# Padding rows written two pairs sooner, a deeper first-layer pipeline, and the addition of grouped results cut into tiles in a transformer layer with routed experts

## The diff under test

It does four things. The zeros of the spare rows at the end of `grouped_x` (1792 KB) are stored at the start, beside the other early loads; the zeros and destinations behind each expert's tokens go out in two lots of four experts, ahead of the duplicates of the third last pair and of the weights `w1`, and no longer ahead of the last pair's duplicate (the table `tab_end` that they need is written first among the tables). In the dense units `down` runs two units behind `up`, where it was one, and the results of the first dense batch are taken one unit later. `combine` works on one 256-wide tile at a time, 16 tiles spread over the units 6 to 14, in place of six whole batches behind six units. GpSimd adds the batches 1 and 3, and the loads and stores wait for whichever engine added a batch.

```diff
+        POOL_ADDS = (1, 3)
+        PIECES = [(r, t) for r in range(NS) if r not in POOL_ADDS for t in range(NT)]
+        PIECES_AT = {6: (1, 1), 7: (1, 1), 8: (0, 1), 9: (1, 1), 10: (1, 1), 11: (1, 1), 12: (0, 1), 13: (1, 1), 14: (1, 1)}
-        COMBINE_AT = {(0, 6): 0, (0, 7): 1, (1, 1): 2, (1, 3): 3, (1, 4): 4, (1, 6): 5}
...
             sp.wait_ge(pad_set, 1)
+            sp.wait_ge(const_set, 9)
+            zeros = mask[:, 0:D]
+            sp.dma_start(xs[NE * REGION:NROWS, 0:D].rearrange("(s p) d -> p s d", p=P),
+                         zeros.unsqueeze(1).broadcast_to([P, SPARE_ROWS // P, D])).then_inc(d_pad, 16)
...
+            def pad(experts):
+                sp.wait_ge(tab_step, 1)
+                sp.wait_ge(pad_set, 2)
+                for e in experts:
+                    end = sp.value_load(tab_end[0:1, e:e + 1], min_val=e * REGION, max_val=e * REGION + NS * SEQ)
+                    sp.dma_start(xs[bass.ds(end, GB), 0:D]..., zeros...).then_inc(d_pad, 16)
+                    sp.dma_start(xs[bass.ds(end, GB), D:D + 1]..., pad_route[:, 2 * e:2 * e + 2]...).then_inc(d_pad, 16)
-            for pair in range(2, NPAIR * NB - 2):
+            for pair in range(2, NPAIR * NB - 3):
                 duplicate(pair)
+            pad(range(0, NE // 2))
+            duplicate(NPAIR * NB - 3)
+            pad(range(NE // 2, NE))
             sp.wait_ge(z_ready, NPAIR * (NB - 1) + HALF)
...
             duplicate(NPAIR * NB - 2)
-            (the zeros of the spare rows, and of all eight experts, after sp.wait_ge(tab_step, TAB))
             duplicate(NPAIR * NB - 1)
...
+            def wait_added(r):
+                if r in POOL_ADDS:
+                    sp.wait_ge(pool_used, POOL_ADDS.index(r) + 1)
+                else:
+                    sp.wait_ge(got_used, len([i for i in range(r + 1) if i not in POOL_ADDS]))
             for r in range(NS):
-                sp.wait_ge(got_used, r + 1)
+                wait_added(r)
                 if r + 2 < NS:
                     load_results(r + 2)
                 store_result(r)
...
+            for n, r in enumerate(POOL_ADDS):                                  # GpSimd
+                pool.wait_ge(d_got[r % 2], 32 * (r // 2 + 1))
+                for t in range(NT):
+                    first, second = (got[r % 2][:, (k * NT + t) * D:(k * NT + t + 1) * D] for k in range(2))
+                    pool.tensor_tensor(first, first, second, ALU.add).then_inc(pool_sum, 1)
+                    pool.wait_ge(pool_sum, 11 * n + 3 * t + 1)
+                    pool.tensor_scalar(first, first, tok_w[:, r, t:t + 1], 1.0, ALU.mult, ALU.mult).then_inc(pool_sum, 1)
+                    pool.wait_ge(pool_sum, 11 * n + 3 * t + 2)
+                    last = pool.tensor_tensor(x_tiles(r, t, 1), first, x_tiles(r, t, 1), ALU.add)
+                    last.then_inc(pool_used if t == NT - 1 else pool_sum, 1)
...
-            def combine(r):                                                    # VectorE
+            def combine(r, t):
                 dve.wait_ge(d_got[r % 2], 32 * (r // 2 + 1))
-                (one add of 1024 columns, then four multiply-adds of 256)
+                first, second = (got[r % 2][:, (k * NT + t) * D:(k * NT + t + 1) * D] for k in range(2))
+                dve.tensor_tensor(first, first, second, ALU.add).then_inc(got_sum, 1)
+                dve.wait_ge(got_sum, PIECES.index((r, t)) + 1)
+                last = dve.scalar_tensor_tensor(x_tiles(r, t, 1), first, tok_w[:, r, t:t + 1], x_tiles(r, t, 1), ALU.mult, ALU.add)
+                if t == NT - 1:
+                    last.then_inc(got_used, 1)
...
                     dve.tensor_tensor(h_sel[e % 2], h_sb[e % 2], mask_bank[e % 2][:, :], ALU.mult)
-                    if m > 0 and e == 0:
+                    if m > 0 and e == 1:
                         result(m - 1, (0, 1))
+                    for piece in itertools.islice(pieces, PIECES_AT.get(n, (0, 0))[0]):
+                        combine(*piece)
                     dve.wait_ge(h_hi_ready, n + 1)
                     dve.tensor_tensor(h_lo[e % 2], h_sel[e % 2], h_hi[e % 2].bitcast(F32), ALU.subtract)
-                    if m > 0 and e == 0:
+                    if m > 0 and e == 1:
                         result(m - 1, (2, 3))
-                    if (m, e) in COMBINE_AT:
-                        combine(COMBINE_AT[m, e])
+                    for piece in itertools.islice(pieces, PIECES_AT.get(n, (0, 0))[1]):
+                        combine(*piece)
...
                 up(n)                                                          # TensorE
                 mask_unit(n)
-                if n > 0:
-                    down(n - 1)
+                if n > 1:
+                    down(n - 2)
+            down(ND * NE - 2)
             down(ND * NE - 1)
```

More of the change, by code:

```diff
@@ L301, in build_layer @@
         got_sum, got_used = sem("got_sum"), sem("got_used")
+        pool_sum, pool_used = sem("pool_sum"), sem("pool_used")
         up_ready, h_ready, mask_ready = sem("up_ready"), sem("h_ready"), sem("mask_ready")
@@ L382, in _ @@
                              free_route[:, 2 * i:2 * i + 2].unsqueeze(2), allow_slow_non_contiguous=True).then_inc(d_pad, 16)
-            for pair in range(2, NPAIR * NB - 2):
+            def pad(experts):
[3 more added lines that the diff above has]
+                    end = sp.value_load(tab_end[0:1, e:e + 1], min_val=e * REGION, max_val=e * REGION + NS * SEQ)
+                    sp.dma_start(xs[bass.ds(end, GB), 0:D].rearrange("(s p) d -> p s d", p=P),
+                                 zeros.unsqueeze(1).broadcast_to([P, 2, D])).then_inc(d_pad, 16)
+                    sp.dma_start(xs[bass.ds(end, GB), D:D + 1].rearrange("(s p) d -> p s d", p=P),
+                                 pad_route[:, 2 * e:2 * e + 2].unsqueeze(2),
+                                 allow_slow_non_contiguous=True).then_inc(d_pad, 16)
+            for pair in range(2, NPAIR * NB - 3):
                 duplicate(pair)
+            pad(range(0, NE // 2))
+            duplicate(NPAIR * NB - 3)
+            pad(range(NE // 2, NE))
             sp.wait_ge(z_ready, NPAIR * (NB - 1) + HALF)
@@ L390, in _ @@
             duplicate(NPAIR * NB - 2)
[L393 to L404, removed]
             duplicate(NPAIR * NB - 1)
@@ L451, in store_result @@
                              x_tiles(b, 0, NT).rearrange("p (t d) -> p t d", t=NT)).then_inc(d_out, 16)
+            def wait_added(r):
[3 more added lines that the diff above has]
+                    sp.wait_ge(got_used, len([i for i in range(r + 1) if i not in POOL_ADDS]))
             def load_results(r):
-                need(sp, got_used, r - 1)
                 for k in range(2):
@@ L1061, in block_tables @@
             def block_tables(part):
-                done = [(0, 5, 10, 15, TAB)[part]]
+                done = [(0, 6, 11, 16, TAB)[part]]
                 def link(ins):
@@ L1085, in block_tables @@
                     dve.wait_ge(d_scatter, 16 * 2 * NT * NS)
+                    link(dve.tensor_copy(tab_end, base[:, :]))
                     link(dve.scalar_tensor_tensor(number, expert, -float(REGION), base[:, :], ALU.mult, ALU.add))
@@ L1107, in block_tables @@
                     link(dve.tensor_copy(tab_exp, owner))
-                    link(dve.tensor_copy(tab_end, base[:, :]))
                     link(dve.tensor_scalar(hot[:, 0:1], channel, float(NE), None, ALU.subtract))
@@ L1234, in _ @@
                     route_head(NB - 1)
-            def combine(r):
-                parts = got[r % 2]
+            def combine(r, t):
                 dve.wait_ge(d_got[r % 2], 32 * (r // 2 + 1))
[L1241 to L1247, removed]
+                first, second = (got[r % 2][:, (k * NT + t) * D:(k * NT + t + 1) * D] for k in range(2))
+                dve.tensor_tensor(first, first, second, ALU.add).then_inc(got_sum, 1)
+                dve.wait_ge(got_sum, PIECES.index((r, t)) + 1)
+                last = dve.scalar_tensor_tensor(x_tiles(r, t, 1), first, tok_w[:, r, t:t + 1], x_tiles(r, t, 1),
+                                                ALU.mult, ALU.add)
+                if t == NT - 1:
+                    last.then_inc(got_used, 1)
+            pieces = iter(PIECES)
             def result(m, tiles):
```

## The computation

```python
x = x + attention(layernorm(x))          # 8 batches x 512 tokens x 256, 16 heads of 64, causal
xt = layernorm(x)                        # then the experts:
gates = softmax(xt @ gate_w)             # 8 experts, the best two of each token
h = gelu(einsum('nd,edh->enh', xt, w1) + b1)       # 256 -> 128
y = einsum('enh,ehd->end', h, w2) + b2             # 128 -> 256
out = einsum('end,ne,n->nd', y, sel, tok_w)        # sum of the two chosen, times the sum of their gates
x = x + out
```

## Where the time went without the edit

| | |
|---|---|
| median of 3 runs | 1066.3 us (1063.61 to 1067.28) |
| profiled execution: own time, span | 1065.12 us, 1063.4 us |
| busy: PE, DVE, ACT, POOL | 1018.3 (96%), 719.8 (68%), 775.9 (73%), 417.5 us (39%) |
| PE busy from 875 to 900, and 900 to 925 us; granted clock | 19.84 and 22.16 of 25 us; 0.93 and 0.86 |
| PE busy from 950 to 975 us (blocks) | 25.00 of 25 us |
| PE, DVE and POOL busy from 1025 to 1050 us (dense units) | 19.75, 20.67 and 0.00 of 25 us |
| waits of PE in the dense units for the low part of VectorE (L1580 and L1577) | 7.2 and 2.6 us |
| dense units: first `up`; last `down`; last addition | starts 997.59; 1057.37 for 1.69; 1059.10 for 1.66 us |

### One profiled run, no edit

The page is one execution under the profiler, slowest core; times in us unless marked ns, Lnnn a source line. Parts: engine busy times, 40 slices in busy tenths (PEclk is TensorE's granted clock), DMA queues, the critical chain, the costliest instruction groups (busy, mean ns, idle before and its releaser), DMA issues.

```text
span 1063.4 us, 19753 instructions
## 1 busy us (share of the span) xinstructions
PE 1018.3 (96%) x6352; PEld 805.4 (76%) x6352; DVE 719.8 (68%) x2233; ACT 775.9 (73%) x1991; POOL 417.5 (39%) x688
## 2 busy tenths in 40 slices
PE   8999999999999999999999999999999997999986
PEld 4778777777777777777777777787777766799875
DVE  5766656767666767766766676676667685487676
ACT  5887878787787778777878686868787776556532
POOL 3333333332633364235422543335332535377700
PEclk9999999999999999999999999999999999899999
DMA  6511111111211112112111221112111248377366
GB/s 217 159 41 41 40 41 40 41 41 41 80 41 40 41 61 54 27 41 70 51 41 40 61 60 36 36 41 70 41 40 41 80 114 205 91 200 217 114 207 199
DMA packets 64053, 83.48 MB, mean 79 GB/s; under 512 B 19152, under 2 KB 51472, under 8 KB 63952
## 3 DMA queue, kind: packets, MB, share of 16 engines
q1 hardware_dynamic: 58672, 67.78, 24.6%
q0 software_dynamic: 5280, 14.45, 3.8%
HBM read 26.03 MB, written 22.58 MB: 46 GB/s over the span
## 4 chain that ended last, share of the span: by engine, by line
PE 69%; DVE 11%; ACT 5%; POOL 5%; issue 5%; DMA 2%; SPq 2%; POOLq 0%; DVEq 0%; ACTq 0%
PE aux_bank L1292 15%; PE kq_bank L1292 15%; PE sc_bank L1345 12%; PE z_bank L1377 11%; PE pt_bank L1359 11%; POOL token_y L597 4%; DVE s_sb L914 3%; ACT pt_sb L664 2%; DVE q_stk L903 2%; ACT s_sb L652 1%; POOL s_sb L525 1%; PE aux_bank L1388 1%; PE aux_bank L1321 1%; DVE x_sb L1245 1%; PE sc_bank L1406 1%
## 5 line engine op out<-in xcount | busy, mean ns | idle before, releaser
L525 POOL TENSOR_SCALAR s_sb<-s_sb,row_inv 128x512 f32<-128x512 f32 x504 | 262.7, 539 | 509.0 <-DVE row_inv L923 507.8
L652 ACT ACTIVATE s_sb<-s_sb,neg_max 128x512 f32<-128x512 f32 (+3 forms) x512 | 282.1, 554 | 16.1 <-DVE neg_max L914 10.1
L914 DVE CUSTOM_DVE_ANT_0 s_sb<-sc_bank,mask 128x512 f32<-128x512 f32 (+3 forms) x512 | 220.3, 486 | 86.1 <-PE sc_bank L1345 85.7
L664 ACT ACTIVATE pt_sb<-pt_bank 128x512 f32<-128x512 f32 (+1 forms) x384 | 198.8, 518 | 54.9 <-PE pt_bank L1359 53.3
L1292 PE MATMUL kq_bank<-xnT,w_split 128*128 128x512 f32 x786 | 212.0, 405 | 2.9 <-DVE k_dup L893 2.0
L1359 PE MATMUL pt_bank<-ident,s_sb 128*128 128x128 f32 x1280 | 188.5, 278 | 15.8 <-ACT pt_sb L664 10.3
L1345 PEld LDWEIGHTS sc_bank<-k_dup,q_stk 128*128 128x128 f32 x1024 | 172.8, 190 | 29.8 <-issue 7.9
L1345 PE MATMUL sc_bank<-k_dup,q_stk 128*128 128x512 f32 (+3 forms) x1024 | 178.9, 317 | 5.3 <-issue 4.8
L1292 PEld LDWEIGHTS kq_bank<-xnT,w_split 128*128 128x128 f32 x786 | 138.3, 188 | 51.9 <-issue 13.0
L1359 PEld LDWEIGHTS pt_bank<-ident,s_sb 128*128 128x128 f32 x1280 | 139.8, 141 | 36.5 <-issue 23.1
L1377 PE MATMUL z_bank<-pt_sb,v_sb 128*64 128x512 f32 (+3 forms) x1024 | 167.0, 447 | 0.4 <-issue 0.4
(11 more groups left out here) (192 smaller groups left out, 1069.6 us busy)
## 6 DMA issues: line engine op xcount, KB each, us to landing
k_dup<-k_dup SPq DMA_DIRECT2D x128, 256.0 KB
xnT<-grouped_x SPq DMA_DIRECT2D x31, 256.0 KB
v_sb<-token_y SPq DMA_DIRECT2D x12, 512.0 KB, 5.6
x_sb<-x SPq DMA_DIRECT2D x8, 512.0 KB, 7.6
y<-x_sb SPq DMA_DIRECT2D x7, 512.0 KB, 6.4
v_sb<-w SPq DMA_DIRECT2D x8, 256.0 KB, 4.1
grouped_x<-mask SPq DMA_DIRECT2D x8, 256.0 KB, 4.3
grouped_x<-mask SPq DMA_DIRECT2D x1, 1792.0 KB, 10.6
```

The costliest lines, as they stand in the source:

```text
L525: last = pool.tensor_scalar(s, s, row_inv[:, head % 2, t:t + 1], 1.0, ALU.mult, ALU.mult)
L652: act.activation(s, s, ACT.Exp, bias=neg_max[:, head % 2, t:t + 1], scale=-1.0, accum_out=row_sum[:, head % 2, t:t + 1]).then_inc(exp_done, 1)
L664: act.activation(pt_sb[:, pair % 2, head % 2, at:at + width], pt_bank[n % 2][:, 0:width], ACT.Copy)\
L914: dve.tensor_tensor_reduce(out=s_sb[:, head % 2, S_AT[t]:S_AT[t] + n], in0=sc_bank[unit][:, at:at + n], in1=mask[:, SEQ - n:SEQ], scale=-S ...
```

## Expected

The prediction took TensorE to bound the kernel nearly everywhere; -5.5 + 1 + 1.5 = -3 us from the profiled 1065.1, -3.8 from the median, gave about 1062.5 us, range 1057.5 to 1067.5.

## Measured

The edit hardly moved the run time (+0.48%).

The changed kernel takes 1071.0 us (median of 5 runs, 1067.66 to 1072.66) against 1065.85 us before (1063.61 to 1067.28): a ratio of 1.0048, with a 95% interval of 1.0034 to 1.0063. The profiled execution took 1071.0 us, with a span of 1069.3 us and a mean granted clock of 0.992 of full speed.

The account below looks back on a forecast made before the run.

Parts of the forecast that it names:

- The dense units, forecast 1.5 us worse: Dense units: VectorE stands for loads of batches 0, 2 and 4; last low part near 1058.9 us against 1057.3.
- the price of the additions and loads on VectorE's path: Dense units: a tile costs 0.42 + 0.42 us, each load 5.6 us, walked from 1021.5 us.
- the way to slower: Dense units and start: GpSimd's batches run longer, batch 5's load 4 us late, third pair stalled 3 us: near 1069 us; slower 0.15.
- The store at the start, forecast 1 us: Start: the 1792 KB fill lands in about 10.6 us ahead of the third pair's duplicate; 1 us of PE waiting.
- The last pair, forecast 5.5 us better: Last pair's scores: duplicate issued some 6 us sooner, 4.81 us PE gap goes, ScalarE still waits about 2 us; 5.5 us gained.
- The 9.8 us are not won, merely moved: Dense units: two units behind should hide PE's 9.8 us wait for VectorE's low part, but the loads decide.

## Review

### Why the prediction was wrong

A gain to 1062.5 us was forecast, and 1071.0 came. **The main cause of the loss is in the dense units:** batches are added in an order in which each load, of about 5.5 us, is issued only when the batch before it in the same buffer has been added, and the next tile is wanted at once. VectorE waited 12.2 us for loads, TensorE 6.73 us at one place behind it, and the granted clock fell (mean 0.86 from 1025 to 1050 us). The dense changes alone, on the old padding, were as slow as the whole (1.0047, the whole 1.0048); the whole change with six buffers (and the sums in a scratch tile), where no load waits for an addition, took 1062.45 us, below the kernel before (0.9966, 0.9952 to 0.998). The second cause is the 1792 KB store at the start: with it moved into the middle of attention the kernel took 1066.62 us, for then the gain of the moved padding sets off most of the dense units' loss.

In the profiled executions the forecast misses by 8.9 us (3 us sooner was added up, the last additions came 5.9 us later), in two terms: 5.0 us for the store at the start and 4.4 us for the dense units, with 0.5 us the other way before the loads. Of the sum itself, 3 us off the profiled 1065.1 is 1062.1 us; the 1062.5 that was named lies 0.4 us above it, and no term of the sum gives the difference.

- **The dense units, forecast 1.5 us worse, were 5.9 us worse.** The mechanism was right: VectorE standing for the first load, then about 4 and 5 us for batches 2 and 4; measured 3.71, 3.30 and 4.92. The step that failed is the price of the additions and loads on VectorE's path, from which the end of the last low part was worked out as 1058.9 us; it ended at 1063.2. A tile was priced at 0.84 us, which is right where GpSimd is still (0.86 us from tile to tile; the batch's own add before had 1024 columns, so its rows alone don't give the price), but beside GpSimd a multiply-add took up to 0.85 instead of 0.48 us and an add up to 0.93 instead of 0.42: from batch 0's first tile to batch 5's that is 2.5 us. From a batch's last addition to the first tile of the next batch in its buffer it took 5.85 and 6.21 us, where 5.6 was priced: 0.9 us more. Batch 5 was waited for 0.27 us; the rest of the 4.3 us stays open. GpSimd's two batches, taken as 8 us each from other work, took 10.2 and 9.1 us. So batch 5 came late, which had been named as the way to slower, with 4 us; but VectorE was as late itself. The clock was left out: behind the 6.73 us stop of TensorE the granted clock was 0.50 for some 4 us.
- **The store at the start, forecast 1 us, cost 6.0 us in the trace.** This term was mis-sized sixfold, and about fourfold in three further traces with the same early store (3.6 to 4.0 us). The price had been guessed from the store's landing time of 10.6 us in another stretch; here the store stood behind 3 MB of inputs, the seven small stores behind it took 10.01 us to issue instead of 6.11, TensorE stood 3.30 us, and the scores behind it ran 2.58 instead of 1.38 us. With the store moved into the middle of attention the stall was gone and 4 of the 5 us came back (1066.62 us, ratio 1.0011).
- **The last pair, forecast 5.5 us better, gave 8.7 us there** (from 8.5 us behind at head 13 of the last batch, counted from 0, to 0.2 ahead at head 15), but 2.9 us had been lost just before it: the second lot of padding delayed the w1 loads by 10.2 us (872.76 against 862.60), of which 5.6 us is the lateness from the start, and ScalarE waited 4.59 us for them. The forecast had not followed what stands behind the padding in its new place, so it is in part luck that the two together, 5.8 us, come near its 5.5. 1.4 us more went between the last scores and the first block. In all the moved padding and its store came out even: the loads are issued at the same time, 1015.7 us, in both traces (1010.9 to 1015.7 us in three more with this early code). With the store out of the way the moved padding did win: the kernel with the store in the middle of attention is some 3.8 us faster than the one with the old padding and the new dense units (ratios 1.0011 and 1.0047, which leave some 2 us open).
- **"The 9.8 us are not won, merely moved" held** for the change as it stands: before, TensorE waited 9.8 us in the dense units for VectorE's low part; now it waits 3.1 us for the low part and 6.7 for the banks that VectorE empties. Going back to one unit of distance took 1072.9 us, so the second unit is not the harm. It does not win by itself either: with VectorE adding all batches in order and two units of distance 1066.87 us were measured (1.0009), and there cutting the additions into tiles costs VectorE some 3.4 us (four tiles 3.42 us, a whole batch 2.85).

Not settled: how much of the dense loss GpSimd's slowing of VectorE makes by itself. In the six-buffer kernel VectorE's instructions are stretched by 5.2 us in all, in the changed kernel by 3.0, and the six-buffer kernel is still faster than the one before; so the slowing alone does not make the loss.

### What to carry to other kernels

When work is handed to a second engine, follow the buffers, not the busy shares: a buffer that is loaded anew costs the additions of its batch plus one load, and an in-order engine that meets the next batch sooner than that stands with all its other work behind it. Here four more buffers, in space whose tenants were gone, took the kernel from 1071.0 to 1062.45 us. A large store moved to an "idle" place was paid for here in what is issued behind it (4 us of the loss came back when it moved on): look at the next transfer that an engine waits for in the new place, too.

### What was not expected of the hardware

GpSimd and VectorE slow each other. With GpSimd adding, VectorE's low part of 512 columns, both inputs in SBUF, took 1.25 us instead of 0.69 and its multiply-add 0.85 instead of 0.48; the mask, with one of its inputs in PSUM, stayed at 0.68 us. GpSimd's add of a tile took 0.72 to 1.18 us, VectorE's 0.42. The Trainium skill says so in "SBUF — State Buffer", "Who interferes with whom": a VectorE instruction with two SBUF inputs contends with a GpSimd instruction that reads SBUF, one with at most one SBUF input and outside the two-port modes does not. The trace agrees on both halves (0.48 to 0.85 us, and 0.68 us for the mask beside GpSimd's add).

Small stores took longer to issue on SyncE's queue behind a large one: seven stores of 1 KB took 10.01 us behind the 1792 KB store, and 5.92 us with that store elsewhere. That is 4.1 of the 5.5 us by which the duplicate behind them was later (46.91 instead of 41.37 us); 1.4 us is the issue of the large store itself. The scores that need the duplicate started at 48.8 us in the kernel before.

Two stops of TensorE cost more than their length. The stretches around the stops of 3.30 and 6.73 us in the changed kernel (columns: stretch; us; PE, PEld, DVE, ACT and POOL busy, with counts; granted clock; DMA share; GB/s):

```profile
52.20:55.50 3.30, 3.30 (x13) 3.11 (x14) 1.95 (x9) 0.00 (x0) 0.00 (x0) 0.50 0.00 0
...
58.80:65.00 6.20, 6.20 (x40) 4.20 (x39) 3.06 (x11) 4.29 (x11) 1.07 (x3) 1.00 0.19 54
...
1036.60:1040.50 3.90, 3.80 (x16) 3.50 (x17) 3.80 (x10) 0.28 (x1) 0.00 (x0) 0.50 0.93 291
```

Behind both stops the granted clock is 0.50, the lower level of 1.2 GHz, for some microseconds: the 3.30 us of standing still at the start made the next head 6.0 us late. Not every stop did this: behind TensorE's 2.85 us for ScalarE near the last pair the granted clock was 1.00 (885.5 to 888.6 us), while in the kernel with the store moved a stop of 2.88 us at the same place was followed by 0.63 (879.4 to 884.0 us).
